# Dividing the attention probabilities before their transposes instead of dividing the attention output

## The chip, the cores and the metric

The kernel runs on one NeuronCore of a Trainium2 chip. Its engines work side by side, each with a queue of its own: TensorE (PE in the profile, with PEld for its weight loads), VectorE (DVE), ScalarE (ACT), GpSimd (POOL), and SyncE (SP), which only issues DMAs. They meet at semaphores. The metric is the device time of one execution in microseconds, the median over runs.

## What is computed

Two layers over x of shape (64, 128, 256), all in float32, 16 heads of 16 columns. The part that the change touches is the softmax of the two attentions of the first layer:

```
qkv = h @ w_qkv + b_qkv                                  # self attention, one window of 128
scores = einsum(q, k) / sqrt(16);  attn = softmax(scores)
o = einsum(attn, v) @ w_so + b_so
...
scores = einsum(q, k) / sqrt(16)                         # cross attention on ctx
top_s, top_i = top_k(scores, 16);  attn = softmax(top_s)
o = einsum(attn, v[top_i]) @ w_co + b_co
```

Behind them come a SwiGLU MLP, and a second layer: attention to 128 prototypes per batch, a router, three experts with a gate, and a sum. The batch is 64.

## The kernel before

**Two stages.** Stage A is the two attentions, batch by batch; stage B is everything behind them, for a group of four batches at once (512 columns per matmul). The steps of both are interleaved, on every engine, by hand-written tables: `FIRST` (stage A alone, with the one-time weight folding as `fold` steps), then `PLAN`, repeated for each of fifteen rounds with the step numbers raised, then `LAST` (stage B of the last group). A row `turn.64` in the table of an engine is that engine's part of the step `turn` with number 64. Nothing else sets the order: each engine takes its table from front to back and waits at semaphores for what a step needs.

**Units and quarters.** Stage A runs in 132 units `u`, two per batch, eight per round. A unit handles eight heads of the self attention of one batch and eight of the cross attention of another. It has four quarters of four heads, `k = 4u .. 4u+3`: two of the self attention (`k % 4 < 2`) and two of the cross attention. The first four units have no cross quarters.

- `scores.u`: PE computes the scores of all four quarters into four PSUM banks. It waits until the exponentials of unit u-1 have been read out of them.
- `soft.k`: DVE finds the row maxima. For a self quarter this is one reduction over 128x512 and one small scaling. For a cross quarter it is the top 16 of each row, with MAX and MATCH_REPLACE twice over four heads, about 4 us. ACT then takes four exponentials into `prob`, and for the self attention it also accumulates the sum `p_sum`.
- `pick.k`: DVE zeroes what is outside the top 16, by four scalar_tensor_tensor instructions with the SBUF inputs `left` and `prob`, and accumulates `p_sum` for the cross attention.
- `turn.k`: PE transposes the four heads of `prob` into bank 4, ACT copies them to `probT`.
- `values.u`: PE multiplies with the values into the first half of bank 5.
- `invert.u`: DVE takes the 16 reciprocals `p_inv` of a unit, and POOL widens them to 128x256 (`p_inv_wide`, line 744). PE transposes that into the second half of bank 5 (line 930) right behind the values.
- `output.u`: ACT copies the second half of bank 5 to `inv` (line 1251), and DVE multiplies the first half by it into `oT` (line 1465), two products of 64x256 that free bank 5.
- `project.i`, `residual.i`, `stats.i`, `norm.i`: the output projection and the next layer norm.

The tile `oT` shares its memory with `qT`, so the profile names line 1465 `qT<-bank,inv`. Banks 4 and 5 serve stage A in turn, banks 6 and 7 stage B. In stage B `mlp_a`/`mlp_b` (lines 1025, 1571, 1575) and `expert_x`/`expert_v` (lines 1096, 1550) are the large steps, and `add` (line 753) is the only large work of POOL.

## Time and profile before

| | us |
|---|---|
| median of 3 runs | 3344.13 |
| lowest and highest | 3341.76, 3347.47 |
| the profiled execution | 3348.2 |
| its span, first to last instruction | 3346.4 |
| mean granted TensorE clock in it | 0.99 |

The profile is one execution. It gives busy time by engine and by group of instructions, and for the idle time in front of an instruction it names what ended it. Matmul durations overlap, since matmuls are pipelined, so the time that a matmul costs is read from start to start. The span is read in parts: the load of the weights up to about 80 us, the rest of the opening (table `FIRST`) up to 237 us, fifteen rounds of 198.6 us (table `PLAN`) with a shorter end, and stage B alone from 3196 us.

### The profile page before, as it was taken

The page shows a single profiled execution, that of the slowest core. Times are in us where ns is not written, and L with a number is a line of the kernel's source. Part 1 is how long each engine was busy: PE and PEld are TensorE (multiplying, and loading weights), DVE is VectorE, ACT ScalarE, POOL GpSimd, SP SyncE. Part 2 cuts the span into 40 slices and gives each one's busy share as a digit, 9 for nine tenths or more (in the row PEclk, how much of TensorE's full clock was granted, in tenths as well). Part 3 has the DMA queues.
Part 4 walks back from the last instruction along what each step waited for, and adds up shares of the span by engine and source line. Part 5 has one row for each costly group of instructions (what it writes and reads, how often), then busy time and mean ns, then how long its engine had stood idle before and what let it go on. Part 6 is the DMA issues. An engine that isn't in the chain of part 4 may idle for free.

```text
span 3346.4 us, 61765 instructions
## 1 busy us (share of the span) xinstructions
PE 3231.4 (97%) x19412; PEld 2155.3 (64%) x19412; DVE 2448.6 (73%) x11694; ACT 2037.0 (61%) x6690; POOL 188.8 (6%) x312
## 2 busy tenths in 40 slices
PE   7879999999999999999999999999999999999989
PEld 5656665666666566665667666566666656666555
DVE  2977777778778777777877777777877877776632
ACT  4765657566575766657566565756657576665523
POOL 1000000000000000000000000000000000000000
PEclk9989999999999999999999999999999999999999
DMA  6111001010100101001010100101000010100000
GB/s 199 49 36 36 11 17 40 15 36 21 33 14 16 40 18 36 14 17 37 15 36 23 36 11 17 40 15 36 23 31 14 16 40 19 36 13 12 25 5 7
DMA packets 102867, 96.34 MB, mean 29 GB/s; under 512 B 17378, under 2 KB 97102, under 8 KB 102030
## 3 DMA queue, kind: packets, MB, share of 16 engines
q1 hardware_dynamic: 102542, 92.40, 8.9%
q8 instruction: 157, 2.57, 0.3%
q14 instruction: 168, 1.38, 0.1%
HBM read 75.39 MB, written 16.97 MB: 28 GB/s over the span
## 4 chain that ended last, share of the span: by engine, by line
PE 85%; DVE 6%; ACT 6%; issue 2%; SPq 1%; DMA 0%; POOL 0%; DVEq 0%; POOLq 0%; ACTq 0%
PE bank L1096 23%; PE bank L1111 11%; PE bank L1025 10%; PE bank L947 7%; PE bank L1039 7%; PE bank L907 6%; PE bank L924 4%; PE score L894 4%; PE bank L964 3%; PE bank L1048 2%; ACT kM L1276 1%; PE bank L930 1%; PE bank L1058 1%; PE bank L1072 1%; ACT probT L1242 1%
## 5 line engine op out<-in xcount | busy, mean ns | idle before, releaser
L1233 ACT ACTIVATE prob<-score,neg_max 128x128 f32<-128x128 f32 x2048 | 655.6, 382 | 207.2 <-DVE neg_max L1429 114.0
L1242 ACT ACTIVATE probT<-bank 128x512 f32<-128x512 f32 x512 | 310.5, 606 | 466.5 <-PE bank L907 465.6
L1025 PE MATMUL bank<-hB,w_m 128*128 128x512 f32 x1024 | 457.1, 593 | 0.0
L1446 DVE SCALAR_TENSOR_TENSOR prob<-left,prob 128x128 f32<-128x128 f32 x1024 | 244.6, 294 | 165.5 <-ACT prob L1233 161.3
L1096 PE MATMUL bank<-xnb,w_e 128*128 128x512 f32 x768 | 362.7, 595 | 0.0
L1096 PE MATMUL bank<-hB,w_e 128*128 128x512 f32 x768 | 361.2, 593 | 0.0
L1111 PE MATMUL bank<-w_e,hidden 128*128 128x256 f32 x1536 | 359.7, 379 | 0.4 <-ACT hB L1212 0.4
L907 PE MATMUL bank<-ident,prob 128*128 128x128 f32 x2048 | 316.0, 277 | 28.8 <-ACT probT L1242 13.8
L907 PEld LDWEIGHTS bank<-ident,prob 128*128 128x128 f32 x2048 | 239.2, 141 | 161.6 <-issue 113.2
L1025 PEld LDWEIGHTS bank<-hB,w_m 128*128 128x128 f32 x1024 | 186.1, 190 | 194.6 <-issue 169.3
L1327 ACT ACTIVATE z<-bank,vectors 128x128 f32<-128x128 f32 x896 | 261.1, 401 | 79.1 <-PE bank L1096 57.9
L1111 PEld LDWEIGHTS bank<-w_e,hidden 128*128 128x128 f32 x1536 | 277.1, 190 | 40.0 <-issue 1.0
L1413 DVE TENSOR_REDUCE rowmax<-score 128x4 f32<-128x512 f32 x256 | 173.7, 678 | 158.0 <-PE score L894 158.0
L1426 DVE MATCH_REPLACE8 left<-top,score 128x128 f32<-128x128 f32 x1024 | 274.9, 278 | 0.0
L1436 DVE MATCH_REPLACE8 left<-top,left 128x128 f32<-128x128 f32 x1024 | 270.8, 275 | 0.0
L1039 PE MATMUL bank<-w_m,hidden 128*128 128x256 f32 x1024 | 232.3, 379 | 0.0
L1096 PEld LDWEIGHTS bank<-xnb,w_e 128*128 128x128 f32 x768 | 137.8, 190 | 139.4 <-issue 139.4
L1423 DVE MAX8 top<-score 128x8 f32<-128x128 f32 x1024 | 225.0, 280 | 0.8 <-PE score L894 0.2
L1233 ACT ACTIVATION_READ_ACCUMULATOR prob<-score,neg_max 128x1 f32 x1024 | 221.6, 216 | 0.0
L1433 DVE MAX8 top<-left 128x8 f32<-128x128 f32 x1024 | 221.6, 278 | 0.0
L1550 DVE SCALAR_TENSOR_TENSOR hidden<-th,z 128x512 f32<-128x512 f32 x224 | 154.8, 697 | 89.2 <-ACT th L1332 88.5
L1096 PEld LDWEIGHTS bank<-hB,w_e 128*128 128x128 f32 x768 | 136.6, 190 | 126.3 <-issue 123.1
(200 smaller groups left out, 5246.6 us busy)
## 6 DMA issues: line engine op xcount, KB each, us to landing
gate_a<-gates SPq DMA_DIRECT2D x128, 128.0 KB, 3.2
ctx_a<-in_ctx SPq DMA_DIRECT2D x64, 128.0 KB, 2.1
ctxT_kept<-ctxT SPq DMA_DIRECT2D x64, 128.0 KB, 2.2
gate_b<-gates SPq DMA_DIRECT2D x16, 512.0 KB, 4.5
ctx_b<-in_ctx SPq DMA_DIRECT2D x16, 512.0 KB, 5.8
ctxT_b<-ctxT_kept SPq DMA_DIRECT2D x16, 512.0 KB, 6.5
out<-z SPq DMA_DIRECT2D x64, 128.0 KB, 1.7
x_late<-in_x SPq DMA_DIRECT2D x40, 128.0 KB, 3.1
```

Source lines behind the costliest of these rows:

```text
L907: last = nc.tensor.transpose(ps[:, j * P:(j + 1) * P], prob[:, quarter_of(k), j, :], ident[:, :])
L947: last = mm(o, a, b, start=i == 0, stop=i == len(pairs) - 1)
L1025: last = mm(ps[:, :], w_m1[:, kk, c0:c0 + P], hB[:, kk, :], start=kk == 0, stop=kk == KC - 1)
L1039: last = mm(o, hidden[:, kk, at:at + P], w_m2[:, kk, :], start=False, stop=kk == MC - 1)
L1096: last = mm(bank[b][:, :], w[:, k0 + kk, c0:c0 + P], source[:, kk, :], start=k0 + kk == 0, stop=k0 + kk == 2 * KC - 1)
L1111: mm(o, hidden[:, j, k * P:(k + 1) * P], w, start=j == chunks[0], stop=False)
L1233: last = f_(prob[:, q, j, :], score[:, q, j, :], ACT.Exp, scale=float(D) ** -0.5, bias=neg_max[:, q, j:j + 1], **kw)
L1242: f_(probT[:, quarter_of(k), :, :].rearrange("p j n -> p (j n)"), ps[:, :], ACT.Copy).then_inc(d, 1)
L1327: last = f_(z[:, k % 2, b * P:(b + 1) * P], ps[:, b * P:(b + 1) * P], ACT.Identity, bias=vectors[:, now[0] - 1, EB + k, b:b + 1])
L1426: n[j] = step(v.match_replace(left[:, j, :], top1[:, j, :], s[:, j, :], GONE))
L1436: n[j] = step(v.match_replace(left[:, j, :], top2[:, j, :], left[:, j, :], GONE))
L1446: last = v.scalar_tensor_tensor(prob[:, q, j, :], left[:, j, :], GONE, prob[:, q, j, :], ALU.is_equal, ALU.mult, accum_out=p_sum[:, u % 2, ...
```

## The change

The reciprocal of the sums is no longer applied to the output of the attention but to the probabilities, ahead of the transposes. A new step `normal.k`, one per quarter, replaces `invert.u`:

- cross quarter: DVE takes the 128x4 reciprocals and multiplies the whole 128x512 of `prob` by them, the reciprocals broadcast along the keys;
- self quarter: DVE takes the 128x4 reciprocals, and POOL does the 128x512 product.

The transposes of `turn.k` now wait for these products. The widening on POOL, the two transposes per unit on PE, the copy to `inv` and the products on DVE go; `output.u` is now one or two copies of 64x256 from bank 5 by ACT, which frees the bank.

```diff
                     elif name == "normal":
+                        if k % QUARTERS < 2:
+                            q = quarter_of(k)
+                            pool.wait_ge(R["inverted"], inverted_at[k] + 1)
+                            pool.tensor_tensor(prob[:, q, :, :], prob[:, q, :, :],
+                                               p_inv[:, q, :].unsqueeze(2).to_broadcast([P, 4, P]), ALU.mult)\
+                                .then_inc(R["scaled"], 1)
...
                 if k % QUARTERS < 2:
-                    pe.wait_ge(R["exped"], soft_at[k] + 1)
+                    pe.wait_ge(R["scaled"], scaled_at[k] + 1)
                 else:
-                    pe.wait_ge(R["picked"], cross_at[k] + 1)
+                    pe.wait_ge(R["normalised"], normal_at[k] + 1)
...
-                pe.wait_ge(R["widened"], u + 1)
-                for c in range(KC):
-                    last = nc.tensor.transpose(
-                        ps[:, (KC + c) * P:(KC + c + 1) * P],
-                        p_inv_wide[:, 8 * c:8 * c + 8, :].rearrange("p h d -> p (h d)"), ident[:, :])
-                last.then_inc(R["valued"], 1)
...
                 elif name == "output":
-                    act.wait_ge(R["valued"], k + 1)
-                    f_(inv[:, :, :].rearrange("p c n -> p (c n)"), bank[5][:, C:], ACT.Copy)\
-                        .then_inc(R["inv_copied"], 1)
+                    ps, d = take(use_a("values", k))
+                    for s in stages_of(k, B):
+                        r = rows_of(k, s)
+                        last = f_(oT[s][r, :, batch_of(k, s) % 2, :],
+                                  ps[r, 0:C].rearrange("p (c n) -> p c n", c=KC), ACT.Copy)
+                    last.then_inc(d, 1)
...
-            def output(u):
...
+            def normal(k):
+                q = quarter_of(k)
+                if k % QUARTERS < 2:
+                    dve.wait_ge(R["exped"], soft_at[k] + 1)
+                    v.reciprocal(p_inv[:, q, :], p_sum[:, q, :]).then_inc(R["inverted"], 1)
+                    return
+                dve.wait_ge(R["picked"], cross_at[k] + 1)
+                after(step(v.reciprocal(p_inv[:, q, :], p_sum[:, q, :])))
+                v.tensor_tensor(prob[:, q, :, :], prob[:, q, :, :],
+                                p_inv[:, q, :].unsqueeze(2).to_broadcast([P, 4, P]), ALU.mult)\
+                    .then_inc(R["normalised"], 1)
```

The tables `FIRST` and `PLAN` are written anew for all engines (`LAST` stays). One line of DVE's:

```diff
-        residual_b.0 soft.62 pick.62 residual_b.1 lnb.4 output.14 normb.4 soft.63 soft.64 soft.65 match.0
-        pick.63 normalise.0 v.7 invert.15 output.15 soft.66 pick.66 router_turn.0 soft.67 route.0 residual.8
+        soft.63 normal.62 pick.63 normal.63 match.0 soft.64 normalise.0 v.7 soft.65 normal.64 soft.66 residual.8
+        normal.65 router_turn.0 pick.66 route.0 soft.67 pick.67 normal.66 stats.8 expert_v.1 expert_v.2
```

**First place: DVE in the opening, unit 5.** `max` and `match_replace` in pairs are a cross search, the p_inv rows the reciprocals, scalar_tensor_tensor the pick. Before:

```order
L1413 TENSOR_REDUCE rowmax<-score 128x4
L1414 TENSOR_SCALAR neg_max<-rowmax 128x4
L1510 TENSOR_SCALAR xn<-x_in,mean_var,rstd 128x256 x2
L1458 RECIPROCAL p_inv<-p_sum 128x16
L1423 MAX top1<-score 128x8 x4
L1426 MATCH_REPLACE left<-top1,score 128x128 x4
L1429 TENSOR_SCALAR neg_max<-top1 128x4
L1433 MAX top2<-left 128x8 x4
L1436 MATCH_REPLACE left<-top2,left 128x128 x4
L1465 TENSOR_TENSOR qT0<-bank5,inv 64x2x128
L1465 TENSOR_TENSOR qT1<-bank5,inv 64x2x128
L1446 SCALAR_TENSOR_TENSOR prob,p_sum<-left,prob 128x128 x4
```

With the change:

```order
L1508 TENSOR_SCALAR xn<-x_in,mean_var,rstd 128x256 x2
L1428 MAX top1<-score 128x8 x4
L1431 MATCH_REPLACE left<-top1,score 128x128 x4
L1434 TENSOR_SCALAR neg_max<-top1 128x4
L1438 MAX top2<-left 128x8 x4
L1441 MATCH_REPLACE left<-top2,left 128x128 x4
L1459 RECIPROCAL p_inv<-p_sum 128x4 x2
L1450 SCALAR_TENSOR_TENSOR prob,p_sum<-left,prob 128x128 x4
```

The products with `inv` ahead of the pick are gone, and two reciprocals stand there, each of which releases a product on POOL.

**Second place: DVE in a round, behind `match.0`** (w_max, the row maxima of the prototype scores). Before:

```order
L1588 TENSOR_REDUCE w_max<-bank6 128x4
L1446 SCALAR_TENSOR_TENSOR prob,p_sum<-left,prob 128x128 x4
L1593 RECIPROCAL w_sum<-w_sum 128x4
L1594 TENSOR_TENSOR z<-z,w_sum 128x512
L1520 TENSOR_TENSOR vM1<-bank5,b_v 128x8x16 x2
L1520 TENSOR_TENSOR vM0<-bank5,b_v 128x8x16 x2
L1458 RECIPROCAL p_inv<-p_sum 128x16
L1465 TENSOR_TENSOR qT0<-bank5,inv 64x2x128
L1465 TENSOR_TENSOR qT1<-bank5,inv 64x2x128
L1423 MAX top1<-score 128x8 x4
```

With the change:

```order
L1584 TENSOR_REDUCE w_max<-bank6 128x4
L1418 TENSOR_REDUCE rowmax<-score 128x4
L1419 TENSOR_SCALAR neg_max<-rowmax 128x4
L1589 RECIPROCAL w_sum<-w_sum 128x4
L1590 TENSOR_TENSOR z<-z,w_sum 128x512
L1518 TENSOR_TENSOR vM1<-bank5,b_v 128x8x16 x2
L1518 TENSOR_TENSOR vM0<-bank5,b_v 128x8x16 x2
L1418 TENSOR_REDUCE rowmax<-score 128x4
L1419 TENSOR_SCALAR neg_max<-rowmax 128x4
L1459 RECIPROCAL p_inv<-p_sum 128x4
L1428 MAX top1<-score 128x8 x4
```

The two self maxima of unit 16 (steps soft.64 and soft.65) stood ahead of w_max before and now stand among the steps behind it.

**Third place: PE in the same stretch of a round, from the prototype transposes (z) on.** Before:

```order
L1065 MATMUL bank7<-ident,z 128x128 x4
L924 MATMUL bank5<-probT,vM1 32x128 x2
...
L924 MATMUL bank5<-probT,vM0 32x128 x2
L930 MATMUL bank5<-ident,p_inv_wide 128x128 x2
L1072 MATMUL bank6<-z,ctx_b 128x128 x4
L1072 MATMUL bank7<-z,ctx_b 128x128 x4
L907 MATMUL bank4<-ident,prob 128x128 x4
```

With the change:

```order
L1067 MATMUL bank7<-ident,z 128x128 x4
L932 MATMUL bank5<-probT,vM1 32x128 x2
...
L932 MATMUL bank5<-probT,vM0 32x128 x2
L1074 MATMUL bank6<-z,ctx_b 128x128 x4
L1074 MATMUL bank7<-z,ctx_b 128x128 x4
L915 MATMUL bank4<-ident,prob 128x128 x4
```

The two transposes of `p_inv_wide` are gone; the last row is turn.64 in both.

## Rows read from the trace of the kernel before

**Rows 1.** The page: busy us, share of the span and instructions of each engine.

```profile
PE 3231.4 (97%) x19412; PEld 2155.3 (64%) x19412; DVE 2448.6 (73%) x11694; ACT 2037.0 (61%) x6690; POOL 188.8 (6%) x312
```

**Rows 2.** Busy us per engine in stretches: from:to, length, then each engine.

```profile
80.00:237.00 157.00, 126.44 (x1060) 99.77 (x1060) 139.24 (x781) 110.60 (x397) 8.72 (x16) 0.89 0.17 53
80.00:120.00 40.00, 35.83 (x328) 28.55 (x328) 36.35 (x210) 32.31 (x122) 1.89 (x4) 1.00 0.31 98
237.00:3196.00 2959.00, 2914.84 (x17604) 1935.42 (x17603) 2251.09 (x10777) 1844.58 (x6049) 165.00 (x266) 1.00 0.08 24
362.00:560.60 198.60, 195.94 (x1198) 130.49 (x1197) 152.28 (x730) 125.58 (x415) 11.15 (x18) 1.00 0.08 25
```

**Rows 3.** Waits of PE, then DVE, in one round: total us, times, longest.

```profile
PE bank L1048 <- ACT hB L1218: 0.7, 1, 0.7
...
DVE prob L1446 <- ACT prob L1233: 10.6, 5, 6.2
DVE rowmax L1413 <- PE score L894: 10.3, 4, 4.2
DVE z L1571 <- ACT th L1299: 9.9, 5, 2.6
```

**Rows 4.** PE around the transposes: start us, us; then the group.

```profile
1621.69 0.44 PE L930 MATMUL bank<-ident,p_inv_wide 128*128 128x128 f32 x2
1621.96 0.81 PE L1111 MATMUL bank<-w_e,hidden 128*128 128x256 f32 x3
...
L930 PE MATMUL bank<-ident,p_inv_wide 128*128 128x128 f32 x264 | 58.4, 303 | 0.0
```

**Rows 5.** Groups on DVE and ACT: busy us, mean ns, idle before.

```profile
L1458 DVE RECIPROCAL p_inv<-p_sum 128x16 f32<-128x16 f32 x132 | 32.5, 246 | 5.9 <-ACT prob L1233 4.0
L1465 DVE TENSOR_TENSOR qT<-bank,inv 64x256 f32<-64x256 f32 x256 | 107.8, 421 | 50.9 <-ACT inv L1251 45.6
L1594 DVE TENSOR_TENSOR z<-z,w_sum 128x512 f32<-128x512 f32 x16 | 11.1, 692 | 0.6
L1414 DVE TENSOR_SCALAR neg_max<-rowmax 128x4 f32<-128x4 f32 x256 | 43.5, 170 | 8.8
L1251 ACT ACTIVATE inv<-bank 128x256 f32<-128x256 f32 x132 | 51.7, 392 | 87.3 <-PE bank L930 86.2
```

**Rows 6.** Twice POOL beside DVE, start us, us; and POOL's group.

```profile
606.16 0.78 POOL L753 TENSOR_TENSOR z<-z,x 128x256 f32<-128x256 f32 x1 [1.42 <-DVE z L1635]
...
606.28 0.82 DVE L1446 SCALAR_TENSOR_TENSOR prob<-left,prob 128x128 f32<-128x128 f32 x1
...
607.02 0.28 DVE L1446 SCALAR_TENSOR_TENSOR prob<-left,prob 128x128 f32<-128x128 f32 x1
...
1610.73 0.73 POOL L753 TENSOR_TENSOR z<-z,x 128x256 f32<-128x256 f32 x1 [10.51 <-DVE z L1635]
...
1611.08 0.48 DVE L1625 SCALAR_TENSOR_TENSOR z<-bank,route,z 128x256 f32<-128x256 f32 x1
...
L753 POOL TENSOR_TENSOR z<-z,x 128x256 f32<-128x256 f32 x64 | 47.2, 737 | 443.5 <-DVE z L1635 443.5
```

**Rows 7.** DVE from the first to the last row of a search and pick.

```profile
83.50 0.88 DVE L1423 MAX8 top<-score 128x8 f32<-128x128 f32 x4
...
87.49 0.43 DVE L1465 TENSOR_TENSOR qT<-bank,inv 64x256 f32<-64x256 f32 x1
87.94 0.29 DVE L1446 SCALAR_TENSOR_TENSOR prob<-left,prob 128x128 f32<-128x128 f32 x1
...
88.91 0.50 DVE L1423 MAX8 top<-score 128x8 f32<-128x128 f32 x2
```

**Rows 8.** PE's long steps, start us, us; the last from the chain.

```profile
1603.68 0.27 PE L962 MATMUL bank<-bias_parts,row_of 128*128 128x256 bf16 x1
...
1605.63 0.60 PE L907 MATMUL bank<-ident,prob 128*128 128x128 f32 x4
...
560.79 6.87 PE bank L1096 x16
```

More of the change, by code:

```diff
@@ L90, in valid @@
         return bool(parts(name, k, n))
-    if name in ("soft", "pick", "turn"):
+    if name in ("soft", "pick", "turn", "normal"):
         return k >= 0 and k % QUARTERS // 2 in stages_of(k // QUARTERS, n)
     return k >= 0 and bool(stages_of(k, n))
-SCALE = {"soft": 8, "pick": 8, "turn": 8, "values": 2, "output": 2, "invert": 2, "scores": 2}
+SCALE = {"soft": 8, "pick": 8, "turn": 8, "normal": 8, "values": 2, "output": 2, "scores": 2}
 NEXT = (("lnb", 3), ("normb", 3), ("turn_b", 3))
@@ L114 @@
+        turn.57 mlp_b.7 mlp_down.0 scores.15 turn.58 mlp_down.1 mlp_down.2 mlp_down.3 mlp_down.4 turn.59
         mlp_down.5 mlp_down.6 mlp_down.7 turn_ctx.7 turn_x.7 values.14 q1k1.7 q2k2.7 turn.60 turn_b.4 turn.61
-        query.0 query.1 scores.16 match.0 turn_ctx.8 turn.62 v.7 turn.63 weights.0 values.15 evidence.0
-        evidence.1 turn.64 router.0 project.8 router_turn.0 expert_x.0 expert_v.0 turn.65 expert_x.1 expert_v.1
-        scores.17 turn.66 expert_x.2 turn.67 expert_v.2 expert_x.3 turn_x.8 expert_v.3 q1k1.8 values.16
@@ L123 @@
-        scores.21 turn.82 mix1.2 turn.83 mix0.3 turn_x.10 turn_ctx.10 turn_b.3 values.20 mix1.3 turn.84
+        query.0 query.1 turn_ctx.8 turn.62 match.0 scores.16 turn.63 v.7 weights.0 values.15 evidence.0
+        evidence.1 turn.64 router.0 project.8 router_turn.0 expert_x.0 expert_v.0 expert_x.1 turn.65 expert_v.1
+        scores.17 expert_x.2 turn.66 expert_v.2 expert_x.3 turn.67 expert_v.3 turn_x.8 values.16 expert_x.4
+        q1k1.8 expert_v.4 q2k2.8 expert_x.5 turn.68 expert_v.5 expert_x.6 turn.69 expert_v.6 turn_ctx.9 turn.70
@@ new lines @@
+        scores.18 expert_x.7 turn.71 v.8 expert_v.7 values.17 expert_x.8 expert_v.8 project.9 turn.72 expert_x.9
+        turn.73 expert_v.9 expert_x.10 scores.19 turn.74 expert_v.10 expert_x.11 turn.75 expert_v.11 values.18
+        turn_x.9 expert_x.12 expert_v.12 q1k1.9 q2k2.9 expert_x.13 expert_v.13 turn.76 mix0.0 turn.77 scores.20
+        v.9 turn.78 mix1.0 turn.79 mix0.1 values.19 turn.80 mix1.1 turn.81 project.10 scores.21 turn.82 mix0.2
+        mix1.2 turn.83 mix0.3 turn_x.10 turn_ctx.10 turn_b.3 values.20 mix1.3 turn.84
@@ L173 @@
[L173 to L174 removed]
+        fold.0 fold.1 fold.2 fold.3 turn_x.-1 q1k1.-1 v.-1 scores.0 turn_x.0 q1k1.0 scores.1 v.0 turn.0 turn.1
+        fold.4 values.0 turn.4 scores.2 turn_ctx.1 turn.5 values.1 fold.5 project.1 turn.8 scores.3 turn_ctx.2
+        turn.9 fold.6 turn_x.1 values.2 q1k1.1 q2k2.1 fold.7 scores.4 v.1 turn.12 fold.8 fold.9 turn.13 fold.10
+        values.3 fold.11 turn.16 project.2 turn.17 fold.12 turn.18 scores.5 turn.19 fold.13 fold.14 turn_x.2
@@ L175 @@
+        turn.42 turn_ctx.6 turn.43 values.10 turn_x.5 v.5 q1k1.5 q2k2.5 turn.44 scores.12 turn.45 turn.46
+        turn.47 fold.26 fold.27 values.11 turn.48 project.6 fold.28 turn.49 turn.50 turn.51 scores.13 values.12
+        turn_x.6 turn_b.3 turn.52
     """,
     "dve": """
-        stats.-1 norm.-1 soft.0 soft.1 stats.0 v.-1 norm.0 soft.4 invert.0 output.0 soft.5 invert.1 v.0 soft.8
-        soft.9 output.1 residual.1 invert.2 stats.1 soft.12 norm.1 soft.13 output.2 v.1 invert.3 soft.16 soft.17
@@ L511, in program, with order_of @@
                     soft_at[step[1]] = len(soft_at)
+        def order_of(engine, own):
+            steps = [step[1] for seg in segments[engine] for stage, step in seg if stage == "A" and step[0] == "normal"]
+            return {k: i for i, k in enumerate(k for k in steps if (k % QUARTERS < 2) == own)}
+        inverted_at, scaled_at, normal_at = order_of("dve", True), order_of("pool", True), order_of("dve", False)
         cross_at = {k: i for i, k in enumerate(k for k in soft_at if k % QUARTERS >= 2)}
```

180 lines of the change are left out of this document (75 added, 105 removed).

## The prediction

> **What bounds the kernel now.** I began with busy time per engine [rows 1]: the matmuls fill 97% of the span, VectorE (DVE) 73%, ScalarE (ACT) 61%, GpSimd (POOL) 6%. A busy share is an average over stages, so I cut the span at the places where the program changes its work [rows 2]. Three parts matter. From 237 to 3196 us, fifteen rounds in which both stages run together, TensorE (PE) is busy for 2914.84 of 2959.00 us: it sets the pace, and one round lasts 198.6 us. The waits inside a round [rows 3] confirm it: the longest total that PE waits for one thing is 0.7 us, while DVE's three largest waits for others make 30.8 us, of 46.3 in which it is idle. So DVE has spare time there. From 80 to 237 us, where attention runs alone with the weight folding, it is the other way round: DVE is busy 139.24 of 157.00 us (89%, and 91% in the first 40 of them) and PE only 126.44. There DVE paces the work. The last 150 us hold stage B alone, in an order which the change leaves as it is. So the same edit is paid in two currencies: what PE loses in work counts in the rounds, what DVE gains in work counts in the opening.
>
> **What leaves PE.** Each of the 132 units loses its two transposes of the spread reciprocals. Their busy time, 58.4 us [rows 4], counts overlap twice. Start to start is the right measure: the two begin at 1621.69 and the next matmul at 1621.96, so they cost 0.27 us. 132 x 0.27 = 35.6 us, and the 58.4 us is the upper bound. Only the units in the rounds, 119 of them, sit where PE paces: 119 x 0.27 = 32 us gained. The other thirteen give nothing. Bank 5 is freed sooner too, since ACT now drains it alone and the product on DVE is gone; PE's waits in a round are short (0.7 us the longest total [rows 3]), so I count 3 us for all rounds, between 0 and 10. The ceiling of the gain is thus 35 us, or 2.3 us per round.
>
> **What changes on DVE.** Out go 132 reciprocals of 128x16 (32.5 us) and 256 products of 64x256 (107.8 us) [rows 5], together 140. In come 256 products of 128x512, all in SBUF with a broadcast second input. The attention over the prototypes already runs this very form at 0.692 us [rows 5]: 177 us. In come also 512 reciprocals of 128x4. The trace has none; a tensor_scalar of 128x4 takes 0.170 us and the reciprocal of 128x16 0.246 us. I take 0.15 us, with 0.1 and 0.25 as ends: 77 us. Net +114 us, 0.86 us per unit with both stages in it, about 7 us per round.
>
> **What changes on ACT.** The copy of 128x256 (51.7 us in all) goes and 256 copies of 64x256 come. At the 0.392 us of the old copy that is +49 us, 3 us per round on an engine with 125 of 198.6 us in use [rows 2]: I cost it at nothing, under PE. If ACT were the last in a place, it would cost at most those 3 us per round.
>
> **What changes on POOL.** The 132 widenings go and 256 multiplications of 128x512 come. The nearest row is z<-z,x, two SBUF inputs of 128x256, 0.737 us [rows 6]. Twice the columns lie between that and 1.47 us; I take 1.35, near the upper end because the work per column dominates. That is 16 x 1.35 = 22 us per round on an idle engine, so POOL's own load costs nothing. Its latency does: a self-attention probability now passes through DVE and POOL, some 1.7 us with the hops (0.15 and 1.35 and two semaphores), before PE may turn it. Most turns stand five or more of PE's us behind the work that they need. The tightest is turn.64 (third place of the order rows): from scores.16 to it PE has 4.3 us of work by the prices below, and the chain through DVE (a maximum, the normalisation, the v bias, a maximum, a reciprocal) and POOL takes 0.87 + 0.94 + 0.5 + 0.87 + 0.15 + 1.35 = 4.7 us and the hops. Behind turn.64 stands the router, which must wait for ACT's copies of the evidence anyway, so I cost it at 0 to 0.6 us per round, inside the 1 us of new waits below.
>
> **What POOL does to DVE.** This is the step that matters. At 606.16 POOL starts one z<-z,x, 0.78 us long, and the DVE instruction prob<-left,prob that begins at 606.28 takes 0.82 us where its neighbours take 0.28 and 0.29 [rows 6]. It ended just after POOL did. Its inputs, left and prob, both lie in SBUF. The DVE instruction z<-bank,route,z at 1611.08, with one of its tensors in PSUM, kept its 0.48 us beside POOL. So a DVE instruction with two SBUF inputs stands still while POOL reads. A POOL step of 1.35 us instead of 0.78 makes it stand still longer. The new DVE order puts such instructions right behind the reciprocal that starts POOL: in the opening two reciprocals and then the pick (the first place of the order rows). Two POOL steps in a row can hold the pick for 1.2 us (one of them) to 2.6 us (both). In a round I count about ten of the 16 POOL steps with a pick, a hidden, an mlp or a prob product close behind: ten times 1.2 us, 12 us per round, if nothing else is waited for.
>
> The Trainium skill says this in SBUF — State Buffer, section "Who interferes with whom": the second port pair of VectorE is shared with GpSimd, as an exclusive lock for a whole instruction, and a VectorE instruction with two SBUF inputs contends with a GpSimd one that reads SBUF. The row just named agrees (0.82 against 0.28 us). The page speaks against this change; without its rule the opening would cost 8 us instead of 18, by the sum below.
>
> **The opening.** Nine units with picks lie between 80 and 237 us. Work: 9 x 0.86 = 8 us. Held picks: eight times 1.2 to 2.6 us, 10 to 20 us. DVE idles 17.8 us there [rows 2], in many short pieces; I let them soak up part and take +18 us in all, between 8 and 28.
>
> **The rounds.** DVE goes from 152.3 to 152.3 + 7 + 12 = 171 us of 196, 87%. It was 89% where it set the pace. PE would wait where the plan leaves DVE no room. The tightest place is between scores.16 and scores.17 of each round. Scores.17 needs the exponentials of the last quarter of unit 16. Behind scores.16 DVE does, in order: a row maximum and its scaling (0.87, 0.69 and 0.17 as the 512-column and the four-column rows of 0.692 and 0.170 give it [rows 5]), the prototype normalisation (0.94, 0.692 and a reciprocal), the v bias (0.5, an estimate from 512 columns in all), another maximum (0.87), a reciprocal, a full top-16 search (3.99 [rows 7]), the residual (1.5, a product of 512 columns and two sums of 256 at 0.42, as the old products of 256), a reciprocal, the router and the route (1.7, seven small instructions at 0.17 to 0.25), a pick (0.97) and half a search (2.0): 13.6 us, and ACT's four exponentials some 1.2 more, a bound from the 0.39 us of its 256-column copy. PE in the same stretch does the projection (1.95, eight matmuls of 256 columns and two small ones, so 0.22 for 256 columns and 0.11 for 128), four expert steps (6.87 together), and by the same measure the v product (eight of 256, 1.7), five sets of four transposes (2.2), the attention values (1.2), the evidence (0.9) and the router (1.2): 16.1 us [rows 8]. One held pick or router product of 1.2 us fills the gap, and PE begins to wait. I take 1 us per round of new waits over all places, 15 us. The ends are 0, if DVE's 46 us of idle time take all of it up, and 6 us per round, if a third of DVE's added 19 us reaches PE.
>
> **Sum.** -32 - 3 + 18 + 15 = -2 us. The profiled execution took 3348.2 us with a span of 3346.4; the median of the three runs is 3344.1, so I apply the difference to the median: **3342 us**, that is no change. With the bounds of the terms that seem reachable the forecast's own range is 3334 to 3352. About 0.2% (6.7 us) is what a measurement of this kernel can tell from none.
>
> **Rivals.** (a) *PE's saving comes through.* If the rounds have the slack that DVE's 46 us of idle time suggest, no new wait reaches PE, and POOL's holds fall into time in which DVE would have waited anyhow. Then -35 + 8 in the opening, or with holds there +18: 3344 - 27 = 3317 and 3344 - 17 = 3327; I say 3320. For it: DVE idles 46 us per round, and the order is written anew around the products. Against it: DVE at 91% in the opening's first part (36.35 of 40), where nothing hides.
> (b) *The shared reads make DVE late in the rounds; slower.* The mechanism is the held instruction with two SBUF inputs; its place is units 16 and 20 of each round and the pairs of POOL steps ahead of an mlp or pick. PE waits 3.5 us per round: -35 + 18 + 53 = +36, so 3380. It turns the result to slower than before from 2.3 - 1.2 = 1.1 us of new PE waits per round, since the opening takes the other 1.2 (18 over 15). For it: 87% load and the row of 0.82 us. Against it: the waits of DVE that can soak it up.
> (c) *Holding does not occur in this form, so the change does not do what its place suggests*, because POOL's second input is a broadcast of four numbers, and the new waits stay away: -35 + 8 = -27, so 3317. It is the lower end of (a) and shares its chance.
>
> **How the numbers follow.** Forecast (the two effects cancel) 0.36; (a) with (c) 0.36; (b) 0.28. The tails of the forecast spill to both sides about evenly, and (a) lies wholly on the fast side. Faster 0.36, same 0.32, slower 0.32. The range must reach into (a) and (b): 3314 to 3374 leaves out roughly 0.07 below (a gain past the ceiling of 35 us less the opening's 5) and 0.12 above (the upper half of (b)).
>
> **What would show it.** PE's transposes of the reciprocals are gone and matmul busy time falls by some 58 us. A round of 196.3 us means no new waits, 198.6 that they ate the gain. The first round's first mlp matmuls start at 237.09 now; 255 would bear out the opening's term, 245 would cut it to work alone. The prob<-left,prob instructions should show a maximum near 1.4 to 1.6 us and a mean well above 0.294, and a POOL product of 1.2 to 1.47 us; if their mean stays at 0.29, the holding is wrong and so is half of the argument. Waits of PE for prob from DVE and POOL should stand high in the list. The forecast fails if the opening is not lengthened at all, or if the rounds lengthen.

## The result and the profile after

The changed kernel is slower. Its median is 3359.93 us against 3347.47 us for the kernel before, measured together: a ratio of 1.0037, with a 95% interval of 1.0028 to 1.0047, so 12 us or 0.37%. (In the runs of the kernel before, those with a mean granted TensorE clock of 0.993 took 3342.2 to 3344.4 us and those with 0.990 took 3347.2 to 3350.2; the profiled execution of before is one of the latter, so between single executions a few us mean nothing.) The profiled execution has a span of 3357.9 us, where that of before had 3346.4.

The page of the kernel after, busy us and share per engine, answers to [rows 1]; its last line is the head of the chain of work that ended last:

```profile
PE 3198.4 (95%) x19148; PEld 2125.8 (63%) x19148; DVE 2644.5 (79%) x12074; ACT 2093.9 (62%) x6814; POOL 415.2 (12%) x436
...
PE 60%; DVE 23%; ACT 12%; issue 4%; SPq 1%; DMA 0%; POOL 0%; DVEq 0%; ACTq 0%; POOLq 0%
```

PE's busy time fell by 33 us and not by the 58 that its 264 transposes of the spread reciprocals had, and which are gone: busy times count overlaps, so other matmuls show more. DVE's rose by 196 us, where the work that the diff adds was put at 114. The chain is what the last instruction of the program waited for, followed back to the start. In the chain of the kernel before, PE had 85%, DVE 6% and ACT 6%; now DVE and ACT together have 35%. PE no longer sets the pace alone.

The same stretches as in [rows 2], from:to, length, then busy us of PE, PEld, DVE, ACT, POOL. The third is one round:

```profile
80.00:237.00 157.00, 114.83 (x989) 90.69 (x987) 146.44 (x754) 105.66 (x370) 24.80 (x25) 0.90 0.08 24
80.00:120.00 40.00, 34.25 (x319) 28.34 (x321) 39.31 (x215) 31.29 (x112) 6.98 (x7) 1.00 0.04 12
...
838.60:1037.90 199.30, 194.33 (x1182) 129.03 (x1181) 164.27 (x754) 129.33 (x422) 25.53 (x26) 1.00 0.08 25
```

By the starts of the first mlp matmuls of each round, the time went here. The first one starts at 240.2 us (237.1 before): 3.1 us later. The next fourteen starts lie 199.45 us apart in the mean (198.66 before): +0.79 each, 11.1 us in all. The step to the last start of all is 3.8 us shorter, and what follows it, stage B alone, 1.1 us longer. So nearly all of the loss is in the rounds, which the PE work alone would have made shorter.

The groups on DVE and POOL (busy us, mean ns of one, idle before and its releaser), beside [rows 5, 6]:

```profile
L751 POOL TENSOR_TENSOR prob<-prob,p_inv 128x512 f32<-128x512 f32 x256 | 277.3, 1089 | 1682.4 <-DVE p_inv L1459 1682.4
L1463 DVE TENSOR_TENSOR prob<-prob,p_inv 128x512 f32<-128x512 f32 x256 | 189.4, 740 | 8.8
L1459 DVE RECIPROCAL p_inv<-p_sum 128x4 f32<-128x4 f32 x256 | 41.8, 171 | 113.2 <-ACT prob L1234 113.2
L1567 DVE SCALAR_TENSOR_TENSOR z<-th,z 128x512 f32<-128x512 f32 x128 | 98.9, 773 | 61.9 <-ACT th L1304 61.9
L1599 DVE TENSOR_TENSOR logit<-logit,w_max 128x12 f32<-128x12 f32 x16 | 11.8, 736 | 0.5
```

GpSimd's product takes 1.09 us. The new reciprocals take 0.17 us. The cross attention's product is the 0.69 us form in most places, but its mean is 0.74, and z<-th,z, which the diff doesn't touch, has a mean of 0.77 (0.689 before). The last row is a small step of the router, the subtraction of the maximum from its logits: 0.74 us, where it took 0.17 before. Something lengthens instructions that were left alone. Here it is seen directly: DVE and then POOL in the opening (start us, us):

```profile
98.54 0.23 DVE L1459 RECIPROCAL p_inv<-p_sum 128x4 f32<-128x4 f32 x2
98.73 0.29 DVE L1450 SCALAR_TENSOR_TENSOR prob<-left,prob 128x128 f32<-128x128 f32 x1
...
98.95 1.12 DVE L1450 SCALAR_TENSOR_TENSOR prob<-left,prob 128x128 f32<-128x128 f32 x1
...
100.00 1.12 DVE L1450 SCALAR_TENSOR_TENSOR prob<-left,prob 128x128 f32<-128x128 f32 x1
...
101.04 0.28 DVE L1450 SCALAR_TENSOR_TENSOR prob<-left,prob 128x128 f32<-128x128 f32 x1
...
98.85 2.11 POOL L751 TENSOR_TENSOR prob<-prob,p_inv 128x512 f32<-128x512 f32 x2 [5.56 <-DVE p_inv L1459]
```

Two reciprocals release two POOL products. The first quarter of the pick had begun before and takes 0.29 us. The second and third each wait out one POOL product (1.12 us), and the fourth, which starts when POOL has ended, takes 0.28. To count this over the whole trace, I took for each DVE line the instructions that overlap a POOL product in time, less the median of the same line elsewhere: 89 us in all. Of them 48 are picks (131 of the 1024 lie beside POOL, at 0.65 us in the mean), 12 cross products (15 of them), 11 z<-th,z (15), 9 the router's subtraction (14 of 16, at 0.82 us against 0.17) and 6 scalings of the row maximum (17). In the first fourteen rounds that is 5.4 us per round, in the opening 12 us. The rest of DVE's 196 us, 107, is the work. The count is good to some 2 us: where the product is made small, further down, it gives -2 instead of 0.

How it reaches PE, in one round: waits of PE (total us, times, longest), beside [rows 3]:

```profile
PE bank L915 <- DVE prob L1463: 0.7, 1, 0.7
PE bank L1050 <- ACT hB L1220: 0.7, 1, 0.7
PE bank L915 <- ACT probT L1244: 0.7, 1, 0.7
PE bank L1027 <- DVE hidden L1571: 0.5, 1, 0.5
```

The second of these was there before. Behind them the list has four more of 0.3 to 0.5 us (for hT, for the v bias and twice for kM); they stand with the same lengths in a reordered kernel further down in which next to nothing is held, so they come with the new order and not with the holding. One of the other three can be followed back in the timeline of POOL, DVE and PE near the start of the round:

```profile
860.45 2.04 POOL L751 TENSOR_TENSOR prob<-prob,p_inv 128x512 f32<-128x512 f32 x2 [18.39 <-DVE p_inv L1459]
...
857.74 0.69 DVE L1567 SCALAR_TENSOR_TENSOR z<-th,z 128x512 f32<-128x512 f32 x1 [0.97 <-ACT th L1304]
...
861.61 1.42 DVE L1567 SCALAR_TENSOR_TENSOR z<-th,z 128x512 f32<-128x512 f32 x1 [1.18 <-ACT th L1304]
...
868.47 0.75 DVE L1571 SCALAR_TENSOR_TENSOR hidden<-bank,b_m,z 128x512 f32<-128x512 f32 x1
...
869.28 3.70 PE L1027 MATMUL bank<-hB,w_m 128*128 128x512 f32 x8 [0.54 <-DVE hidden L1571]
```

Two POOL products run from 860.45. z<-th,z starts at 861.61 and takes 1.42 us, twice its 0.69 four us earlier. Then DVE works without a gap (a product for hidden, a whole search, one more z<-th,z) up to the hidden of 868.47, so the 0.73 us are still there when PE comes for it: PE stands still for 0.54 us. The wait for probT at 954.82 goes back, through ACT, to two POOL products at 944.25 that held a pick (0.41 and 1.11 us for two of its quarters), and that for prob at 1018.15 to a pick at 1009.33 (1.16 and 0.80 us for two of its quarters; the second of these lies beside POOL's next step, the z<-z,x of 1010.31, which the count above leaves out).

### The profile page after: what moved, and what is told of

It is laid out like the page before. It is cut to its first block, busy times and chain, and to the rows that moved or that the text cites. A ratio compares the mean times of both kernels' runs of the same rounds, so it can differ in the third digit from the quotient of the medians.

```text
span 3357.9 us, 61611 instructions
## 1 busy us (share of the span) xinstructions
PE 3198.4 (95%) x19148; PEld 2125.8 (63%) x19148; DVE 2644.5 (79%) x12074; ACT 2093.9 (62%) x6814; POOL 415.2 (12%) x436
## 4 chain that ended last, share of the span: by engine, by line
PE 60%; DVE 23%; ACT 12%; issue 4%; SPq 1%; DMA 0%; POOL 0%; DVEq 0%; ACTq 0%; POOLq 0%
PE bank L1098 13%; PE bank L1027 10%; PE bank L949 7%; PE bank L1041 7%; PE bank L915 4%; PE bank L1113 4%; ACT prob L1234 3%; DVE prob L1450 3%; PE score L902 3%; DVE left L1431 3%; PE bank L966 2%; DVE left L1441 2%; DVE top L1428 2%; PE bank L1050 2%; ACT z L1332 2%
## 5 line engine op out<-in xcount | busy, mean ns | idle before, releaser
L751 POOL TENSOR_TENSOR prob<-prob,p_inv 128x512 f32<-128x512 f32 x256 | 277.3, 1089 | 1682.4 <-DVE p_inv L1459 1682.4
L1450 DVE SCALAR_TENSOR_TENSOR prob<-left,prob 128x128 f32<-128x128 f32 x1024 | 292.5, 340 | 32.8 <-ACT prob L1234 24.0
```

The source lines that it names most:

```text
L1450: last = v.scalar_tensor_tensor(prob[:, q, j, :], left[:, j, :], GONE, prob[:, q, j, :], ALU.is_equal, ALU.mult, accum_out=p_sum[:, q, j:j ...
```

## The experiments

The theory, called H in the expectations: GpSimd's product costs the time because it reads SBUF while DVE has instructions that want a second SBUF input. The rivals: L, it costs the time because self attention's probabilities now pass through one more engine before PE may turn them; T, the new order of the steps is what costs; and, for DVE, that its added work alone makes it late. All ratios are to the kernel before, run on the same chip (3347.1 us in the first two groups of runs, 3345.9 in the last). The kernel after stands in this list as 3359.9, from the runs of the section above.

**GpSimd's product almost taken away.** In the kernel after, POOL multiplies one key column of 128 for each head:

```diff
-pool.tensor_tensor(prob[:, q, :, :], prob[:, q, :, :],
-                   p_inv[:, q, :].unsqueeze(2).to_broadcast([P, 4, P]), ALU.mult)
+pool.tensor_tensor(prob[:, q, :, 0:1], prob[:, q, :, 0:1],
+                   p_inv[:, q, :].unsqueeze(2), ALU.mult)
```

> The changed kernel, but GpSimd multiplies only the first key column of each head (128x4 instead of 128x512), so most of the self attention's division is left out; waits, tables and VectorE's work stay. What goes is the 1.04 us for which GpSimd reads beside VectorE (some 80 us of held VectorE time in the profile of the change) and most of the 1.1 us of latency. Theory H (holding makes the rounds late): a round falls from 199.4 to about 197.3, total about 3325 to 3332. Theory W (VectorE's own cross product, 177 us of work, makes them late): little, 3350 to 3357. Theory T (the new tables themselves are tight): little, 3350 to 3357.

Measured: 3312.6 us, ratio 0.9898 (0.9882 to 0.9915). The product of POOL costs 47 us in the kernel after, nearly four times what the whole change lost. DVE's busy time falls to 2554.4 us, 90 less, though DVE executes the same instructions: that is the 89 us of the count above, found in another way.

**The cross attention's product almost taken away.** The same edit on DVE's product, POOL's left as it is:

```diff
-v.tensor_tensor(prob[:, q, :, :], prob[:, q, :, :],
-                p_inv[:, q, :].unsqueeze(2).to_broadcast([P, 4, P]), ALU.mult)
+v.tensor_tensor(prob[:, q, :, 0:1], prob[:, q, :, 0:1],
+                p_inv[:, q, :].unsqueeze(2), ALU.mult)
```

> The changed kernel, but VectorE multiplies only the first key column of each head in the cross attention's product (most of that division is left out); GpSimd's product, waits and tables stay. 256 x 0.6 us of VectorE work go, 9.6 us per round. Theory W: the round falls to about 197, total about 3320, and the opening shrinks by some 6 us of it. Theory H: holding stays, so 3340 or more. Theory T: 3350 or more, but for the opening.

Measured: 3328.8 us, ratio 0.9943 (0.9928 to 0.9958). 31 us for 137 us of DVE's busy time.

**Both almost taken away.**

> Both products cut to the first key column. What is left of the change is the removed transposes, the copies on ScalarE, the small reciprocals and the new tables. Theories H and W: PE paces the rounds again, 196.3 us each, total 3300 to 3312. Theory T: the rounds stay above 198 us, total 3335 or more.

Measured: 3301.7 us, ratio 0.9864 (0.985 to 0.9879). So T falls: with neither product the new order gives rounds of 196.1 us against 198.6 before. With POOL's product gone, that of DVE costs 11 us (3312.6 less 3301.7), not 31. The two costs are not independent: work on DVE is cheap as long as nothing holds it.

**The kernel before without the transposes of the reciprocals.** PE's two transposes per unit are left out (so the reciprocals that scale the result are not the right ones), and ACT copies the other half of bank 5 in their place:

```diff
-for c in range(KC):
-    last = nc.tensor.transpose(ps[:, (KC + c) * P:(KC + c + 1) * P],
-                               p_inv_wide[:, 8 * c:8 * c + 8, :]..., ident[:, :])
-last.then_inc(R["valued"], 1)
...
-f_(inv[:, :, :]..., bank[5][:, C:], ACT.Copy)
+f_(inv[:, :, :]..., bank[5][:, 0:C], ACT.Copy)
```

> The kernel before without the two transposes of the widened reciprocals per unit (the division then uses wrong numbers; ScalarE copies the first half of bank 5 instead of the second, at the same size). It measures the term that the prediction put at 32 + 3 us: 3308 to 3314 if start-to-start prices hold and PE paces the rounds. If other waits take its place: 3325 or more.

Measured: 3325.3 us, ratio 0.9936 (0.9921 to 0.995). What PE loses is worth 22 us, not 35. A round is 197.6 us, 1.0 shorter and not 2.2. In before, eight pairs of transposes took 2.2 us of a round, start to start; when they go, part of that comes back. The timeline of PE in this kernel shows a wait of 0.48 us where the kernel before has 0.11:

```profile
881.25 2.02 PE L943 MATMUL bank<-hT,w_qkv 128*128 128x128 f32 x16 [0.48 <-ACT hT L1256]
```

One pair of transposes stood ahead of this matmul, and ACT's copies of hT are 0.48 us later than PE is now. That is 0.4 of the 1.2 us. PE has no other wait of 0.1 us or more in the round that grew by as much, so where the other 0.8 us go is open. By the starts of the first mlp matmuls, 15 of the 22 us come in the first fourteen rounds and 5 in the opening (231.7 against 237.1), where the prediction counted nothing. How much of these 5 is the transposes is open as well, because the granted clock from 80 to 237 us was 0.92 in this execution and 0.89 in that of the kernel before.

**A GpSimd step that only writes.** In the kernel after, POOL's product is replaced by zeros written to a tile that nobody reads, nearly as long:

```diff
-pool.tensor_tensor(prob[:, q, :, :], prob[:, q, :, :], ...p_inv..., ALU.mult)
+pool.memset(junk[:, :], 0.0)
```

> Left out: the self attention's division by its sums. In place of its product GpSimd writes zeros into a tile of 128x896 that nobody reads (about as long as the product, but it reads nothing from SBUF), and only then tells TensorE that the probabilities are ready. So the delay for TensorE stays, and what goes is GpSimd reading SBUF while VectorE does. Theory H (the 47 us that the product costs come from GpSimd's SBUF reads holding VectorE's instructions): the pick beside GpSimd's step falls back to 0.29 us, VectorE's busy time falls by about 80 us from 2645 us, and the time is 3313 to 3325 us. Rival L (they come from the delay: TensorE waits for the product before it can turn the probabilities): VectorE's busy time also falls if holding exists, but the time stays at 3345 to 3362 us. A time between says how the 47 us split.

Measured: 3307.5 us, ratio 0.9883 (0.9868 to 0.9898), 5 us under the kernel with the small product and lower than I expected of H; why it is faster still was not found. GpSimd's step still stands for 0.84 us between the reciprocal and TensorE, and it costs nothing: L falls. The group and the place in the timeline (DVE, and POOL among it):

```profile
L754 POOL MEMSET junk<- 128x896 f32 x256 | 216.2, 844 | 1712.0 <-DVE p_inv L1461 1707.2
...
668.80 0.84 POOL L754 MEMSET junk<- 128x896 f32 x1 [0.92 <-DVE p_inv L1461]
669.35 0.31 DVE L1421 TENSOR_SCALAR neg_max<-rowmax 128x4 f32<-128x4 f32 x1
669.43 0.29 DVE L1452 SCALAR_TENSOR_TENSOR prob<-left,prob 128x128 f32<-128x128 f32 x1
```

POOL writes until 669.64. The quarter of a pick that starts at 669.43 takes its 0.29 us beside it, and so do the others: 258 quarters of picks overlap such a step in this trace, at 0.286 us in the mean (131 at 0.65 beside the product in the kernel after). So it is the reading, not GpSimd's being at work, that holds the pick.

**Holding without delay.** POOL multiplies one column, tells PE, and then multiplies a 128x512 tile of weights by itself into a tile that nobody reads:

```diff
+pool.tensor_tensor(prob[:, q, :, 0:1], prob[:, q, :, 0:1], p_inv[:, q, :].unsqueeze(2), ALU.mult)
+    .then_inc(R["scaled"], 1)
+pool.tensor_tensor(junk[:, :, :], w_so[:, :, :], w_so[:, :, :], ALU.mult)
```

> Left out: most of the self attention's division by its sums. GpSimd multiplies only the first key column of each head, tells TensorE, and then multiplies another 128x512 tile by itself into one that nobody reads: the load on VectorE stays, the delay for TensorE goes. Theory H (holding): the pick beside GpSimd's step stays at 0.65 us or more in the mean, VectorE's busy time stays near 2640 us, and the time is 3345 to 3362 us. Rival L (delay): the time falls to 3312 to 3325 us though VectorE is held as before.

Measured: 3350.8 us, ratio 1.0012 (1.0003 to 1.0022). 38 us of the 47 come back, with PE's probabilities ready nearly as early as with the small product (0.28 us behind the reciprocal in the median in both, against 1.12 in the kernel after; 0.90 against 0.75 in the mean, since the second step of a pair stands behind the first one's reading). Two of the three waits of PE that came with the holding are back, those for probT and prob; that for hidden is not:

```profile
PE bank L922 <- ACT probT L1251: 0.8, 1, 0.8
PE bank L1057 <- ACT hB L1227: 0.7, 1, 0.7
PE bank L922 <- DVE prob L1470: 0.7, 1, 0.7
```

By the same count as above the held time is 81 us here against 89. 8 us less of it and 9 us less of time go together as H wants, but a few us of the rest may be delay: this kernel doesn't tell them apart.

**Only the order changed.** Nothing is left out. The reciprocals of the self attention's sums, and with them POOL's products, are moved a place or two so that the product runs beside a search for the largest scores. Two of some twenty such moves in DVE's tables:

```diff
-normal.55 mlp_b.3 normal.57 normal.56 mlp_b.4 soft.58
+normal.55 mlp_b.3 mlp_b.4 normal.56 normal.57 soft.58
...
-soft.18 normal.16 normal.17 v.1 pick.18 soft.19
+soft.18 pick.18 normal.16 normal.17 v.1 soft.19
```

> Nothing is left out; only the order is another: the reciprocals of the self attention's sums are moved a place or two in VectorE's order, and GpSimd's products with them, so that a product runs beside the search for the sixteenth largest score (which reads PSUM) rather than beside the pick, the product of hidden or the MLP's instructions (which read two tiles of SBUF). Theory H: the 80 us by which VectorE's instructions are held fall to 30 to 50, and the time falls by half or less of what the product cost: 3335 to 3350 us, as long as the later reciprocals do not make TensorE wait. Rival L (delay): the moved reciprocals come later for TensorE, and the time rises to 3358 to 3370 us.

Measured: 3313.7 us, ratio 0.9903 (0.9886 to 0.9919): 46 us better than the kernel after and 1.0% faster than the kernel before. I had expected half or less of the holding to remain; the count gives 4 us of 89. The page, POOL's group and DVE's pick:

```profile
PE 3189.3 (96%) x19148; PEld 2125.6 (64%) x19148; DVE 2552.9 (77%) x12074; ACT 2097.6 (63%) x6814; POOL 402.6 (12%) x436
...
L751 POOL TENSOR_TENSOR prob<-prob,p_inv 128x512 f32<-128x512 f32 x256 | 265.2, 1041 | 1690.2 <-DVE p_inv L1459 1690.2
...
L1450 DVE SCALAR_TENSOR_TENSOR prob<-left,prob 128x128 f32<-128x128 f32 x1024 | 237.2, 287 | 89.0 <-ACT prob L1234 78.5 <-DVE left L1441 0.9 <-issue 0.3
```

The same 12074 DVE instructions take 92 us less than in the kernel after. The place in the round that was followed above, in this order:

```profile
850.18 0.23 DVE L1459 RECIPROCAL p_inv<-p_sum 128x4 f32<-128x4 f32 x2
850.32 0.86 DVE L1428 MAX8 top<-score 128x8 f32<-128x128 f32 x4
...
854.22 0.67 DVE L1567 SCALAR_TENSOR_TENSOR z<-th,z 128x512 f32<-128x512 f32 x1
855.01 0.75 DVE L1571 SCALAR_TENSOR_TENSOR hidden<-bank,b_m,z 128x512 f32<-128x512 f32 x1
...
850.42 2.04 POOL L751 TENSOR_TENSOR prob<-prob,p_inv 128x512 f32<-128x512 f32 x2 [21.77 <-DVE p_inv L1459]
```

POOL's two products end at 852.46, inside the search, and z<-th,z takes 0.67 us again. A round is 196.4 us, and the waits for prob L1463, probT and hidden are no longer in PE's list.

**The same order with the small product.** It separates the holding from what the order might do by itself:

> Left out: the self attention's division for all but the first key column, as in e2_pool_tiny, here in the order of e6_after_pick. It tells how much of the 46 us that e6_after_pick won over the changed kernel is the holding, and how much is the order alone. Theory H (all of it is holding: with only 4 us of holding left, taking GpSimd's product away gives next to nothing): 3308 to 3315 us, within 5 us of e6_after_pick. Rival (the new order is better by itself, for its later reciprocals or earlier picks): well below e2_pool_tiny's 3312.6, at 3275 to 3300 us, and then the product still costs what it did.

Measured: 3312.8 us, ratio 0.9899 (0.9885 to 0.9914). Within 1 us of the full product in the same order, and of the small product in the old order (3312.6). The moves are worth nothing of their own; all of their 46 us are the holding.

**All products on VectorE.** In the order of the kernel after, DVE makes the self attention's products too and POOL none:

```diff
-v.reciprocal(p_inv[:, q, :], p_sum[:, q, :]).then_inc(R["inverted"], 1)
+after(step(v.reciprocal(p_inv[:, q, :], p_sum[:, q, :])))
+v.tensor_tensor(prob[:, q, :, :], prob[:, q, :, :], ...p_inv..., ALU.mult).then_inc(R["inverted"], 1)
```

> Nothing is left out: the self attention's products are made by VectorE as well, in the place where their reciprocals stood, and GpSimd makes none. VectorE has 256 products of about 0.69 us more (177 us), and loses the 80 us by which GpSimd's steps held it. Theory H with the price of VectorE's work as the cross product showed it (31 us of time for 104 us of work, so 0.3 us for each): +53 us for the work, less the 47 us that GpSimd's product cost: 3360 to 3375 us. Rival (VectorE has room, and only its being held at the wrong places costs): under 3350 us. If VectorE becomes the bound in the rounds, over 3380 us.

Measured: 3351.1 us, ratio 1.0014 (1.0005 to 1.0024). Between the two expectations: the work costs 39 us more than the small product did, not 53. The price of 0.3 us for each was too high, because its 104 us of work stand in no run: between the two kernels that it was taken from, DVE's busy time differs by 137 us. 31 us for 137 are 0.23 for each, and for 177 us of work they give 40. One round in windows shows DVE with 5 us more than in the kernel after, and the round still shorter:

```profile
839.30:1038.10 198.80, 194.19 (x1181) 128.83 (x1180) 169.47 (x768) 129.04 (x423) 8.14 (x10) 1.00 0.08 25
```

So 170 us more of DVE's busy time, spread over the places of the reciprocals, cost less than 90 us of holding. At the three places followed in the kernel after, what was held stood in front of work that PE waited for; whether the plain work falls into DVE's waits instead was not traced.

**All products on GpSimd.** In the good order, the cross attention's products go to POOL too, each placed ahead of a search or of the row maxima:

```diff
-after(step(v.reciprocal(p_inv[:, q, :], p_sum[:, q, :])))
-v.tensor_tensor(prob[:, q, :, :], prob[:, q, :, :], ...p_inv..., ALU.mult).then_inc(R["normalised"], 1)
+v.reciprocal(p_inv[:, q, :], p_sum[:, q, :]).then_inc(R["inverted"], 1)
```

> Nothing is left out. The cross attention's products go to GpSimd too, each put so that it runs beside a search or the row maxima; VectorE keeps only the reciprocals. VectorE loses 256 products (177 us of its busy time), GpSimd gets 256 more of 1.04 us. By the price of VectorE's cross product in the changed kernel (31 us of time) less a few us of new holding (each product beside a two-SBUF-input instruction would add 1 us, an estimated 2 to 4 of them in a round): 3288 to 3305 us against 3313.7 for e6_after_pick. Rival (TensorE waits for a cross product that comes 0.4 us later and behind another one on GpSimd): 3315 to 3335 us.

Measured: 3316.3 us, ratio 0.9911 (0.9894 to 0.9927): not better than 3313.7, and my expectation was wrong. By the runs above at most 12 us were left to win (3313.7 less the 3301.7 with neither product), 5 of them in the rounds (196.4 against 196.1 us) and 5 in the opening (the first mlp matmul at 236.4 against 231.1). And holding came back, 34 us by the count, mostly in instructions that I had not looked out for: the scalings of the row maxima (12 us), the normalisation xn (10 us), sums for the mix (7 us) and the variances (4 us). The timeline of DVE and POOL at one xn:

```profile
723.85 0.38 DVE L1504 TENSOR_SCALAR xn<-x_in,mean_var,rstd 128x256 f32<-128x256 f32 x1
724.01 1.12 POOL L753 TENSOR_TENSOR prob<-prob,p_inv 128x512 f32<-128x512 f32 x1 [0.85 <-DVE p_inv L1461]
724.15 1.13 DVE L1504 TENSOR_SCALAR xn<-x_late,mean_var,rstd 128x256 f32<-128x256 f32 x1
```

The normalisation xn reads one SBUF tensor (and two columns of scalars). The one that had begun before POOL took 0.38 us, the one that began beside it 1.13.

All kernels in one table. "Held" is the count described above, beside GpSimd's products or what stands in their place (a dash where there is none); "round" is the median of fourteen rounds.

| kernel | DVE busy, us | held, us | round, us | time, us |
|---|---|---|---|---|
| before | 2448.6 | - | 198.6 | 3347.1 |
| before, no transposes of reciprocals | 2446.4 | - | 197.6 | 3325.3 |
| both products small | 2423.1 | -2 | 196.1 | 3301.7 |
| GpSimd writes only | 2547.7 | 1 | 196.2 | 3307.5 |
| GpSimd's product small | 2554.4 | -2 | 196.7 | 3312.6 |
| the same in the other order | 2544.4 | -2 | 196.4 | 3312.8 |
| after, other order | 2552.9 | 4 | 196.4 | 3313.7 |
| all products on GpSimd | 2415.0 | 34 | 196.7 | 3316.3 |
| VectorE's product small | 2507.7 | 84 | 197.3 | 3328.8 |
| holding without delay | 2635.3 | 81 | 199.0 | 3350.8 |
| all products on VectorE | 2724.1 | - | 198.9 | 3351.1 |
| after | 2644.5 | 89 | 199.4 | 3359.9 |

## Why the prediction was wrong

The forecast was no change, 3342 us; the kernel is slower by 0.37%. The time lies inside the range, but the mechanism that decided it was rival (b), with its cause and its side right and its 3380 us too high. Its 3.5 us of new waits per round are close to what the runs show, 3.3 (199.4 in the kernel after, 196.1 with both products small). That 3360 lies inside the range is luck: a gain of some 24 us that no term foresaw made up for most of the waits, and the opening cost less than I gave it. By the steps of the prediction:

**PE's saving (35 us): too large.** The kernel before without the transposes gained 22 us. A step that failed is "start to start is the right measure". It is right for what the instructions take, but not for what is won when they go: 1.0 us per round, not 2.2. A third of the difference is a wait for ACT that comes out, the rest is open. And "the other thirteen give nothing" left out the opening, where up to 5 of the 22 us lie. The 3 us for an earlier free bank 5 were not tried apart.

**DVE's work (+114 us): nearly right.** The rise of 196 us less the held time of 89 is 107. The reciprocal took 0.17 us for the 0.15 assumed, the product 0.69.

**POOL's product (1.35 us): too long.** It takes 1.04 us when nothing holds it. By the Trainium skill, GPSIMD Engine Reference, section "Elementwise — side-by-side cycle accounting", a tensor_tensor costs about 2.6 cycles per element at 1.2 GHz, which would be an estimated 1.11 us for 512 columns; the measured 1.04 us is a little under that.

**The latency of POOL at nothing: right.** Writing only, with nearly the same delay for TensorE (0.84 us for 1.04), is the second fastest kernel in the table. The place that I named as the tightest, scores.16 to scores.17 with turn.64 between them, has one wait of 0.42 us in the kernel after, at 913.69 for the v bias, and the reordered kernel has it too (0.4). Turn.64 and scores.17 themselves don't wait, though the router's subtraction between them was held there in each of the first fourteen rounds (0.82 us): one held product didn't fill that gap. The waits that go with the holding arose at the mlp of the round's start, before scores.18 and at turn.82, each behind a POOL product that held a DVE instruction.

**The holding: mechanism right, both numbers wrong.** The prediction had the pick standing still for the length of a POOL step, and two steps in a row holding it twice: that is what 98.95 and 100.00 show. I had put it at 12 us per round; it is 5.4. And I let only 1 us per round of new waits reach PE; the order without holding gives rounds 3.0 us shorter. So the amount was more than twice too large and the share of it that reaches PE was 0.6, not 0.08. The step that failed, and that decided the time, is "I take 1 us per round of new waits over all places". It leaned on DVE's 46 us of idle time, though the rival's condition (it decides from 1.1 us per round) was just above it. Idle time elsewhere in a round cannot take up a delay that stands at the head of a chain: from the held z<-th,z at 861.61 to PE's wait at 869.28 DVE had no gap of more than 0.11 us.

**The opening (+18 us): wrong, +3.** The first round's first mlp matmul starts at 240.2, below the 245 that work alone was to give. The held time in the opening is 12 us, inside the 10 to 20 that I gave, and DVE is 98% busy in its first 40 us. What I left out is that the new order itself starts that part earlier: the first scores with a cross attention in them run at 74.7 us, 6.0 before their old 80.7. From there to the first mlp matmul it takes 165.5 us against 156.4, so 9 us longer. With both products small the first mlp starts at 231.1, and with POOL's alone small at 231.5, so POOL's product costs 8.7 us there and DVE's 0.4. All of these are starts in single executions, and the kernel before without its transposes is at the first mlp matmul at 231.7 in the old order, so the +3 is good to a few us and not more.

**The sum by what was measured:** the saving in PE gives 22 us, the order and the absence of the old DVE products some 24 more (3325.3 to 3301.7), DVE's product takes back 11 and POOL's 47: 3347 - 22 - 24 + 11 + 47 = 3359, against the 3360 measured. (These are steps of one path from kernel to kernel, so that they add up says nothing by itself; their sizes do.) The terms in the prediction were -32, -3, +18 and +15. The 24 us were nowhere in it; 21 of them come in the first fourteen rounds (197.6 to 196.1 us each). Which part of them is the order and which the work that DVE loses (140 us of old products and reciprocals) was not tried apart.

The Trainium skill's rule (SBUF — State Buffer, "Who interferes with whom") was named in the prediction with 8 us against 18 for the opening. The two kernels that take reading and delay apart bear it out: a GpSimd step that only writes left the pick at 0.29 us, one that reads and delays nothing much made it 0.54 in the mean of 182 (holding without delay).

## What to carry to other kernels

Before giving VectorE's work to GpSimd, list what VectorE does while GpSimd reads SBUF: in these runs products of two SBUF tensors and tensor_scalar steps from SBUF to SBUF that began beside a reading GpSimd instruction stood still until it ended, even one of 128x12, and the searches and reductions did not. The same 256 products on GpSimd cost 47 us in one order and 1 us in another, so the place decides and not the engine. And an idle share of an engine does not absorb a hold at the head of a dependent chain: at the one followed here 0.54 of 0.73 us reached PE, and over the kernel about half of all held time did (46 us of 85).

## What the runs showed of the hardware that I had not expected

**One SBUF input can be enough.** I had taken the hold for a matter of two SBUF inputs. The row above (xn, one SBUF tensor, 1.13 against 0.38 us) and the scaling of the row maximum, 128x4 (0.53 us beside POOL's product, 0.17 elsewhere, 17 times), say otherwise. The second is lengthened even beside the step that only writes: 0.31 us at 669.35 and 0.32 in the mean of 17, where the pick behind it was not. The Trainium skill has both in the same section of SBUF — State Buffer: tensor_scalar can run in a mode that takes the second port pair, reads and writes alike, and then contends with GpSimd whatever GpSimd does. The trace agrees. The z<-th,z and pick lines read two SBUF tensors and were held by reads alone: beside the step that only writes they took 0.69 and 0.29 us, as elsewhere.

**Searches are not held.** MAX8 and MATCH_REPLACE8 read SBUF or PSUM and write SBUF; in the reordered kernel 628 MAX8 of the first pass lie beside POOL's products with a mean of 0.277 us, against 0.283 for the others. A reduction was not held either: w_max<-logit, in SBUF, took 0.166 us beside POOL in 14 rounds of the kernel after and elsewhere alike.

**The holding goes both ways.** In the kernel after, two timeline rows, DVE and POOL:

```profile
962.22 0.66 DVE L1546 SCALAR_TENSOR_TENSOR hidden<-th,z 128x512 f32<-128x512 f32 x1
...
962.38 1.40 POOL L751 TENSOR_TENSOR prob<-prob,p_inv 128x512 f32<-128x512 f32 x1 [0.84 <-DVE p_inv L1459]
```

DVE's product was first, kept its 0.66 us, and POOL's took 1.40 instead of 1.04. 28 products begin beside such a hidden and 36 beside a quarter of a pick that had begun before. Over all 256 POOL's time above 1.04 us is 12.6 us, and that is the difference between its mean of 1.089 us in the kernel after and 1.041 in the reordered one.
